# Two tiles' evaluations interleaved with the brackets on ScalarE and GpSimd, and a last norm whose root and shift are made per output group

## The chip, the cores and the metric

The kernel runs on one core of a Trainium2 chip. The metric is the device time of one execution in microseconds (us); the median of several runs counts. TensorE is PE in the profile (its weight loads are PEld), VectorE is DVE, ScalarE is ACT, GpSimd is POOL, and SyncE, which issues most transfers, is SP.

## What is computed

A graph layer on 2048 nodes with 256 features, in two steps; the adjacency has 2048 x 2048 entries.

```python
h = relu(layernorm(x))
S = adj + eye;  Rf = S / rowsum(S);  Rb = S / colsum(S)[:, None]
Xf = Xb = Xa = h;  Z = 0
for s in range(2):
    logits = (Xa @ W1) @ W2 @ (Xa @ W3).T
    # per row: keep the largest entries until their softmax sum reaches 0.9
    A = softmax(where(kept, logits, -inf))
    Xf = Rf @ Xf;  Xb = Rb @ Xb;  Xa = A @ Xa
    Z += Xf @ U1[s] + Xb @ U2[s] + Xa @ U3[s]
Y = h + Z
out = x + layernorm(Y) * gamma + beta
```

The kernel finds the cut of a row without sorting. It takes the exponentials of a row, guesses a threshold, measures how much mass lies above it, narrows a bracket around the wanted threshold, and then searches the few entries near it exactly.

## The kernel before, in words

The rows are cut into 16 tiles of 128 rows. Every engine has its own program, written out by hand, and the engines meet only at semaphores; an engine runs its instructions strictly in the order written, so the order in the source is the schedule. The step from about 560 us to the end is the second one (s = 1). There each tile u goes through this chain:

- PE writes the logits, DVE takes the row maximum (`row_maximum`, L1243), ACT the exponentials (`exponentials`, L983).
- POOL makes the first threshold (`grow` and `first_guess`, L418 to L434; the threshold itself is L431).
- Three evaluations on ACT (`evaluate(i, u)`, i = 0, 1, 2), each a `relu_sum` (L989) and a `sign_sum` (L997) over 2048 columns. After each one POOL runs `bracket_guess(i, u)` (sixteen small instructions from L279 to L310), which writes the next threshold `tr`. ACT's next evaluation of that tile waits for it; after the third, DVE's search does.
- DVE searches (`search_window`, first instruction L1254, last L1291), POOL judges (`judge`, L476 to L482), PE turns the flags (`turn_flags`, L724), DVE reads them (L1376) and masks the tile (`mask`, L1366 to L1393; the last pass is L1391).
- PE transposes the masked tile in four pieces (L780), ACT copies each piece from PSUM (`copy_pt`, L1009), PE multiplies (L794). Between tiles PE runs the adjacency products (L759 to L761), and DVE adds the results (`add_z` L1448, `read_acc` L1442 and L1443).
- The last norm of a tile: ACT sums the row (L1066), POOL divides by -256 (`set_mean`, L515), ACT sums the squares (L1071), POOL makes root and shift (`set_scale`, L522 to L524), ACT normalizes (L1076), DVE finishes a group of `OUT_ROWS` tiles (L1173 to L1175), SP stores it.

These run as a pipeline. All engines loop over n, and one pass is called slot n here. In slot n DVE reads the flags of tile n-4, takes the maximum of tile n, masks tile n-4, adds tile n-5 and searches tile n-2. PE turns the flags of tile n-4, and multiplies it. ACT evaluates tiles n-2 (third time), n-1 (second) and n (first), and copies tile n-4. POOL's order in slot n is: first bracket of n-1, mean and scale of the norm, third bracket of n-2, `grow` of n, second bracket of n-1, judge of n-3, first guess of n.

## Time and profile before

| | |
|---|---|
| median of 3 runs | 1004.78 us (1003.75 to 1005.34) |
| the profiled execution | 1003.5 us; span 999.9 us |
| PE busy | 837.7 us (84%) |
| DVE busy | 754.1 us (75%) |
| POOL busy | 557.0 us (56%) |
| ACT busy | 553.9 us (55%) |
| mean granted PE clock | 0.935 of 2.4 GHz |

The span runs from the first to the last instruction; 3.6 us of the execution lie around it. The busy shares are means over stages with different limits. The changed code runs from about 560 us on, so what counts is what each engine waits for there. A number in square brackets at the end of a timeline row is how long the engine stood idle before the instruction, and what it waited for. The clock is 1.0 at 2.4 GHz and 0.5 at 1.2 GHz; a window's mean mixes the two.

### The profile page before, as it was taken

The page shows a single profiled execution, that of the slowest core. Times are in us where ns is not written, and L with a number is a line of the kernel's source. Part 1 is how long each engine was busy: PE and PEld are TensorE (multiplying, and loading weights), DVE is VectorE, ACT ScalarE, POOL GpSimd, SP SyncE. Part 2 cuts the span into 40 slices and gives each one's busy share as a digit, 9 for nine tenths or more (in the row PEclk, how much of TensorE's full clock was granted, in tenths as well). Part 3 has the DMA queues.
Part 4 walks back from the last instruction along what each step waited for, and adds up shares of the span by engine and source line. Part 5 has one row for each costly group of instructions (what it writes and reads, how often), then busy time and mean ns, then how long its engine had stood idle before and what let it go on. Part 6 is the DMA issues. An engine that isn't in the chain of part 4 may idle for free. (4 is left out here: it accounts for less than half of the span.)

```text
span 999.9 us, 14247 instructions
## 1 busy us (share of the span) xinstructions
PE 837.7 (84%) x4326; PEld 701.5 (70%) x4326; DVE 754.1 (75%) x1966; ACT 553.9 (55%) x745; POOL 557.0 (56%) x1440
## 2 busy tenths in 40 slices
PE   0887999999999989899694888887789888879993
PEld 0776887878788878698684777666577666658772
DVE  6768899899989987343756887697878768779753
ACT  3365666666666663358654746557665655763203
POOL 3025445654566452156877577787777778776103
PEclk9977999999999999989897999998899888889997
DMA  5049667757776760000000412222211120722301
GB/s 177 1 139 282 175 216 200 237 184 217 204 232 191 201 195 6 1 1 1 1 1 1 178 75 85 86 85 84 86 50 44 76 85 9 256 85 76 114 22 43
DMA packets 25300, 109.99 MB, mean 110 GB/s; under 512 B 2944, under 2 KB 10880, under 8 KB 19072
## 3 DMA queue, kind: packets, MB, share of 16 engines
q1 hardware_dynamic: 22912, 92.23, 25.5%
q0 software_dynamic: 2304, 16.78, 8.7%
q8 instruction: 35, 0.57, 0.2%
q14 instruction: 49, 0.40, 0.1%
HBM read 73.35 MB, written 35.65 MB: 109 GB/s over the span
## 5 line engine op out<-in xcount | busy, mean ns | idle before, releaser
L1009 ACT COPY pt<-trp 128x512 f32<-128x512 f32 x128 | 72.3, 588 | 221.1 <-PE trp L780 195.0
L989 ACT ACTIVATE junk<-e,tr 128x2048 fp8e4<-128x2048 f32 x64 | 128.1, 2002 | 71.1 <-POOL tr L431 44.5
L794 PE MATMUL ms<-xa,pt 128*128 128x256 f32 x512 | 136.4, 420 | 33.1 <-ACT pt L1009 33.1
L794 PEld LDWEIGHTS ms<-xa,pt 128*128 128x128 f32 x512 | 104.7, 213 | 51.6 <-issue 37.0
L997 ACT ACTIVATE junk<-e,tr 128x2048 fp8e4<-128x2048 f32 x64 | 128.2, 2003 | 4.6
L794 PE MATMUL ms<-hy,pt 128*128 128x256 f32 x512 | 115.9, 379 | 0.8 <-ACT pt L1009 0.8
L1254 DVE SCALAR_TENSOR_TENSOR win<-e,tr 128x1024 f32<-128x1024 f32 x64 | 82.5, 1289 | 45.1 <-POOL tr L310 43.8
L1265 DVE MAX8 cand<-win 128x8 f32<-128x128 f32 x512 | 105.3, 279 | 2.2
L794 PEld LDWEIGHTS ms<-hy,pt 128*128 128x128 f32 x512 | 94.8, 190 | 13.4 <-issue 1.2
L780 PE MATMUL trp<-ident,e 128*128 128x128 f32 x512 | 75.2, 288 | 25.9 <-DVE p_inv L1393 24.4
L746 PE MATMUL acc<-h_split,st_hi 128*128 128x512 f32 x256 | 96.1, 414 | 0.0
L780 PEld LDWEIGHTS trp<-ident,e 128*128 128x128 f32 x512 | 64.8, 149 | 39.3 <-DVE p_inv L1393 28.7
L1370 DVE MATCH_REPLACE8 e<-ties,e 128x2048 f32<-128x2048 f32 x36 | 81.9, 2276 | 0.0
L1391 DVE SCALAR_TENSOR_TENSOR e<-e,t_star 128x2048 f32<-128x2048 f32 x32 | 75.6, 2362 | 7.7 <-issue 5.7
L1243 DVE TENSOR_REDUCE neg_max<-lg 128x1 f32<-128x2048 f32 x32 | 73.0, 2280 | 9.4 <-PE lg L706 9.4
L476 POOL TENSOR_SCALAR cut<-found 128x1 f32<-128x1 f32 x32 | 11.5, 359 | 110.5 <-DVE pick L1291 97.5
L747 PE MATMUL acc<-h_split,st_lo 128*128 128x256 f32 x256 | 72.6, 284 | 0.0
L983 ACT ACTIVATE e<-lg,neg_max 128x2048 f32<-128x2048 f32 x32 | 63.3, 1978 | 8.6 <-DVE neg_max L1243 8.6
L1248 DVE TENSOR_TENSOR st_lo<-trp,st_hi 128x512 fp32r<-128x512 f32 x64 | 43.6, 686 | 18.3 <-ACT st_hi L976 18.3
L705 PE MATMUL lg<-k_hi,q_both 128*128 128x512 f32 x128 | 54.7, 428 | 3.0 <-DVE k_lo L1211 1.7
L746 PEld LDWEIGHTS acc<-h_split,st_hi 128*128 128x128 f32 x256 | 49.7, 194 | 10.3
L976 ACT CAST st_hi<-trp 128x512 fp32r<-128x512 f32 x64 | 37.4, 586 | 32.5 <-PE trp L737 31.7
(229 smaller groups left out, 2119.5 us busy)
## 6 DMA issues: line engine op xcount, KB each, us to landing
s_rows<-in_adj_dram SPq DMA_DIRECT2D x16, 1024.0 KB, 8.8
st_store<-st_hi SPq DMA_DIRECT2D x32, 512.0 KB, 3.1
st_store<-st_lo SPq DMA_DIRECT2D x32, 512.0 KB, 4.1
colacc<-in_adj_dram POOLq DMA_DIRECT2D x16, 1024.0 KB, 11.1
st_even<-st_store SPq DMA_DIRECT2D x8, 2048.0 KB, 8.1
st_odd<-st_store SPq DMA_DIRECT2D x8, 2048.0 KB, 8.1
x_in<-in_x_dram SPq DMA_DIRECT2D x2, 1024.0 KB, 7.1
x_again<-in_x_dram SPq DMA_DIRECT2D x1, 2048.0 KB, 11.7
```

The costliest lines, as they stand in the source:

```text
L746: nc.tensor.matmul(acc[:, :], st_hi[:, half, b, :], h_split[:, j, :], start=(j == 0), stop=False)
L747: last = nc.tensor.matmul(acc[:, 0:D], st_lo[:, half, b, :], h_split[:, j, 0:D], start=False, stop=(j == NT - 1))
L780: last = nc.tensor.transpose(trp[j % 2][:, b * P:(b + 1) * P], e[:, a % NK, cols], ident[:, :])
L794: last = nc.tensor.matmul(ms[:, 0:D], pt[:, j % 2, b, :], rhs[:, i, :], start=(i == 0), stop=(i == NT - 1))
L989: nc.scalar.activation(junk[:, :], e[:, k, :], ACT.Relu, bias=tr[:, k, 0:1], scale=-1.0, accum_out=gs[:, k, 0:1], saturate=False).then_inc ...
L997: nc.scalar.activation(junk[:, :], e[:, k, :], ACT.Sign, bias=tr[:, k, 0:1], scale=-1.0, accum_out=gs[:, k, 1:2], saturate=False).then_inc ...
L1009: nc.scalar.copy(pt[:, j % 2, :, :], trp[j % 2][:, :]).then_inc(pt_copied, 1)
L1243: V.tensor_reduce(neg_max[:, k:k + 1], lg[:, :], AX_X, ALU.max, negate=True).then_inc(max_done, 1)
L1254: yield h, V.scalar_tensor_tensor(win[:, :], part, threshold, part, op, ALU.mult, accum_out=sc[:, sums + h:sums + h + 1])
L1265: last = V.max(cand[:, h * NSEG // 2 + i, :], win[:, i * P:(i + 1) * P])
L1370: yield V.match_replace(row, ties[:, 8 * i:8 * i + 8], row, 0.0)
L1391: seq.step(V.scalar_tensor_tensor(e[:, k, :], e[:, k, :], t_star[:, k:k + 1], e[:, k, :], ALU.is_ge, ALU.mult, accum_out=p_sum[:, k:k + 1]))
```

## The change

It has two parts.

Part 1 reorders the slots. On ACT, slot n was: third evaluation of n-2, second of n-1, copies 0 and 1 of tile n-4, exponentials of n, copies 2 and 3, first evaluation of n, last norm. It becomes: second evaluation of n-1, exponentials of n, last norm, first evaluation of n, copies 0 and 1, the relu half of the third evaluation of n-1, copy 2, its sign half, copy 3. On POOL the slot becomes: root and shift of the norm where a group is due, judge of n-3, `grow` and first guess of n, then the second bracket of n-1, the first bracket of n, the third bracket of n-1. So the third evaluation of a tile comes one slot earlier, and ahead of the loop ACT gets `evaluate(2, 3)` and POOL the brackets (0, 4) and (2, 3).

Part 2 changes the last norm. ACT's sum applies the factor -1/256 itself and writes `mean`, so `set_mean` and its semaphore go. Root and shift are made once for each output group (tiles 0 to 3, 4 to 7, 8 to 11, 12 to 14, and 15), and ACT normalizes a group in a row. The instructions of PE, DVE and SP keep their order.

```diff
-            def set_mean(a):
-                pool.wait_ge(y_summed, a + 1)
-                pool.tensor_scalar(mean[:, a:a + 1], y_sum[:, a:a + 1], -1.0 / D, None, ALU.mult).then_inc(mean_set, 1)
-
-            def set_scale(a):
-
-                col = slice(a, a + 1)
-                pool.wait_ge(y_squared, a + 1)
+            def set_scales(n):
+
+                first, last = OUT_ROWS[n]
+                cols = slice(first, last)
+                pool.wait_ge(y_squared, last)
...
             bracket_guess(1, 3)
+            bracket_guess(0, 4)
+            bracket_guess(2, 3)
             for n in range(5, NT + 8):
-                if live(n - 1):
-                    bracket_guess(0, n - 1)
-                if live(n - 7):
-                    set_mean(n - 7)
-                if live(n - 8):
-                    set_scale(n - 8)
-                if live(n - 2):
-                    bracket_guess(2, n - 2)
-                if live(n):
-                    grow(1, n)
-                if live(n - 1):
-                    bracket_guess(1, n - 1)
+                if n - 7 in LAST_OF:
+                    set_scales(LAST_OF.index(n - 7))
                 if live(n - 3):
                     judge(1, n - 3)
                 if live(n):
+                    grow(1, n)
                     first_guess(1, n)
+                if live(n - 1):
+                    bracket_guess(1, n - 1)
+                if live(n):
+                    bracket_guess(0, n)
+                if live(n - 1):
+                    bracket_guess(2, n - 1)
...
+            def last_norm(n):
+                if n - 7 in LAST_OF:
+                    normalize(LAST_OF.index(n - 7))
+                if live(n - 7):
+                    sum_squares(n - 7)
+                if live(n - 6):
+                    sum_rows(n - 6)
...
             evaluate(0, 4)
+            evaluate(2, 3)
             for n in range(5, NT + 8):
                 a = n - 4
-                if live(n - 2):
-                    evaluate(2, n - 2)
                 if live(n - 1):
                     evaluate(1, n - 1)
+                if n > 5 and live(n):
+                    exponentials(1, n)
+                last_norm(n)
+                if live(n):
+                    evaluate(0, n)
                 if live(a):
                     copy_pt(NT + a, 0)
                     copy_pt(NT + a, 1)
-                if n > 5 and live(n):
-                    exponentials(1, n)
+                if live(n - 1):
+                    relu_sum(1, 2, n - 1)
                 if live(a):
                     copy_pt(NT + a, 2)
+                if live(n - 1):
+                    sign_sum(1, 2, n - 1)
+                if live(a):
                     copy_pt(NT + a, 3)
-                if live(n):
-                    evaluate(0, n)
-                if live(n - 8):
-                    normalize(n - 8)
-                if live(n - 7):
-                    sum_squares(n - 7)
-                if live(n - 6):
-                    sum_rows(n - 6)
```

In the rows that follow, lines of the changed kernel are a few lower: relu and sign halves are L984 and L992 there, copies L1004, exponentials L978, the norm's three L1061, L1066 and L1073, a bracket's first instruction L278.

ACT, one full slot of the loop, before: first evaluation, norm, third and second evaluation, copies, exponentials, copies.

```order
L989 ACTIVATE junk,gs<-e,tr 128x2048
L997 ACTIVATE junk,gs<-e,tr 128x2048
L1076 ACTIVATE hy<-hy,sq_sum,rstd 128x256
L1071 ACTIVATE y_junk,sq_sum<-hy,mean 128x256
L1066 ACTIVATE y_junk,y_sum<-hy 128x256
L989 ACTIVATE junk,gs<-e,tr 128x2048
L997 ACTIVATE junk,gs<-e,tr 128x2048
L989 ACTIVATE junk,gs<-e,tr 128x2048
L997 ACTIVATE junk,gs<-e,tr 128x2048
L1009 COPY pt<-trp 128x512 x2
L983 ACTIVATE e,full<-lg,neg_max 128x2048
L1009 COPY pt<-trp 128x512 x2
```

The same engine, one full slot of the changed kernel (no group of the norm is due in it).

```order
L984 ACTIVATE junk,gs<-e,tr 128x2048
L992 ACTIVATE junk,gs<-e,tr 128x2048
L978 ACTIVATE e,full<-lg,neg_max 128x2048
L1066 ACTIVATE y_junk,sq_sum<-hy,mean 128x256
L1061 ACTIVATE y_junk,mean<-hy 128x256
L984 ACTIVATE junk,gs<-e,tr 128x2048
L992 ACTIVATE junk,gs<-e,tr 128x2048
L1004 COPY pt<-trp 128x512 x2
L984 ACTIVATE junk,gs<-e,tr 128x2048
L1004 COPY pt<-trp 128x512
L992 ACTIVATE junk,gs<-e,tr 128x2048
L1004 COPY pt<-trp 128x512
```

All four copies now stand behind the first evaluation of tile n, and the last two behind halves of the third evaluation of tile n-1.

POOL, from the end of one slot into the next, before: judge, first guess, then the bracket that waits for the evaluation just released (`mass_done0`). The names in brackets are the semaphores waited for; `pool_seq` is POOL's own.

```order
L476 TENSOR_SCALAR cut<-found 128x1 [waits pool_seq,found_set,guess_set2]
L477 TENSOR_SCALAR guess_pad<-above,target 128x1
L478 TENSOR_SCALAR guess_pad<-found,t_star,guess_pad 128x1 [waits pool_seq]
L480 TENSOR_SCALAR guess_pad<-found,guess_pad 128x1 [waits pool_seq]
L482 TENSOR_SCALAR flag<-guess_pad,cut 128x1 [waits pool_seq]
L429 TENSOR_TENSOR guess_pad<-full,expo 128x1 [waits pool_seq,exp_done,flag_set]
L430 TENSOR_TENSOR guess_pad<-guess_pad,grown 128x1 [waits pool_seq]
L431 TENSOR_SCALAR tr<-guess_pad 128x1 [waits pool_seq]
L432 TENSOR_SCALAR tail<-full 128x1
L279 TENSOR_SCALAR guess_pad<-gs 128x1 [waits mass_done0,pool_seq,guess_set0]
```

The same engine and place in the changed kernel: judge, `grow`, first guess, then a bracket that waits for an evaluation released a slot earlier (`mass_done1`).

```order
L475 TENSOR_SCALAR cut<-found 128x1 [waits pool_seq,found_set,window_set]
L476 TENSOR_SCALAR guess_pad<-above,target 128x1
L477 TENSOR_SCALAR guess_pad<-found,t_star,guess_pad 128x1 [waits pool_seq]
L479 TENSOR_SCALAR guess_pad<-found,guess_pad 128x1 [waits pool_seq]
L481 TENSOR_SCALAR flag<-guess_pad,cut 128x1 [waits pool_seq]
L419 TENSOR_SCALAR guess_pad<-neg_max,pre_guess 128x1 [waits max_done,pool_seq,pre_set,flag_set]
L421 TENSOR_TENSOR grown<-euler,guess_pad 128x1 [waits pool_seq]
L428 TENSOR_TENSOR guess_pad<-full,expo 128x1 [waits pool_seq,exp_done]
L429 TENSOR_TENSOR guess_pad<-guess_pad,grown 128x1 [waits pool_seq]
L430 TENSOR_SCALAR tr<-guess_pad 128x1 [waits pool_seq]
L431 TENSOR_SCALAR tail<-full 128x1
L278 TENSOR_SCALAR guess_pad<-gs 128x1 [waits mass_done1,pool_seq,guess_set0]
```

The bracket of tile n, which needs the evaluation just released, moved behind a whole bracket of tile n-1.

ACT, the end of the program, before: each tile's norm is followed by the next tile's sums.

```order
L1076 ACTIVATE hy<-hy,sq_sum,rstd 128x256
L1071 ACTIVATE y_junk,sq_sum<-hy,mean 128x256
L1066 ACTIVATE y_junk,y_sum<-hy 128x256
L1076 ACTIVATE hy<-hy,sq_sum,rstd 128x256
L1071 ACTIVATE y_junk,sq_sum<-hy,mean 128x256
L1076 ACTIVATE hy<-hy,sq_sum,rstd 128x256
```

The same place in the changed kernel.

```order
L1066 ACTIVATE y_junk,sq_sum<-hy,mean 128x256
L1061 ACTIVATE y_junk,mean<-hy 128x256
L1073 ACTIVATE hy<-hy,sq_sum,rstd 128x256 x3
L1066 ACTIVATE y_junk,sq_sum<-hy,mean 128x256
L1073 ACTIVATE hy<-hy,sq_sum,rstd 128x256
```

Tiles 12 to 14 are normalized together, between the row sum and the squares of tile 15.

## Rows read from the trace of the kernel before

**Rows 1.** Busy time by engine in one slot: window, length, busy (instructions), PEclk, DMA.
```profile
762.60:792.00 29.40, 24.54 (x107) 19.72 (x106) 22.50 (x61) 18.17 (x23) 21.67 (x60) 0.88 0.20 72
```

**Rows 2.** Waits from 605 to 900 us: waiter, releaser, sum, times, longest.
```profile
POOL guess_pad L279 <- ACT junk L997: 42.6, 10, 4.3
ACT junk L989 <- POOL tr L431: 37.1, 10, 5.3
DVE win L1254 <- POOL tr L310: 36.6, 9, 6.3
```

**Rows 3.** Timeline of POOL through one slot: start, duration, instruction, idle before.
```profile
759.74 0.30 POOL L476 TENSOR_SCALAR cut<-found 128x1 f32<-128x1 f32 x1
...
762.58 0.23 POOL L431 TENSOR_SCALAR tr<-guess_pad 128x1 f32<-128x1 f32 x1
...
767.37 0.19 POOL L279 TENSOR_SCALAR guess_pad<-gs 128x1 f32<-128x1 f32 x1 [4.26 <-ACT junk L997]
...
770.83 2.48 POOL L402 TENSOR_TENSOR guess_pad<-guess_pad,minus_one 128x1 f32<-128x1 f32 x1
...
774.01 0.24 POOL L515 TENSOR_SCALAR mean<-y_sum 128x1 f32<-128x1 f32 x1
...
775.41 0.19 POOL L279 TENSOR_SCALAR guess_pad<-gs 128x1 f32<-128x1 f32 x1
...
789.05 0.30 POOL L476 TENSOR_SCALAR cut<-found 128x1 f32<-128x1 f32 x1
```

**Rows 4.** Timeline of DVE: one mask to the next, and one mask pass later.
```profile
658.43 2.36 DVE L1391 SCALAR_TENSOR_TENSOR e<-e,t_star 128x2048 f32<-128x2048 f32 x1
...
662.96 1.28 DVE L1254 SCALAR_TENSOR_TENSOR win<-e,tr 128x1024 f32<-128x1024 f32 x1 [0.45 <-POOL tr L310]
...
682.29 2.35 DVE L1391 SCALAR_TENSOR_TENSOR e<-e,t_star 128x2048 f32<-128x2048 f32 x1
...
770.53 2.35 DVE L1391 SCALAR_TENSOR_TENSOR e<-e,t_star 128x2048 f32<-128x2048 f32 x1
```

**Rows 5.** Timelines of DVE, ACT and PE in the slot of rows 3.
```profile
763.25 2.27 DVE L1243 TENSOR_REDUCE neg_max<-lg 128x1 f32<-128x2048 f32 x1
...
778.33 1.07 ACT L1009 COPY pt<-trp 128x512 f32<-128x512 f32 x2
779.29 1.98 ACT L983 ACTIVATE e<-lg,neg_max 128x2048 f32<-128x2048 f32 x1
783.70 0.58 ACT L1009 COPY pt<-trp 128x512 f32<-128x512 f32 x1 [2.34 <-PE trp L780]
787.78 0.58 ACT L1009 COPY pt<-trp 128x512 f32<-128x512 f32 x1 [3.50 <-PE trp L780]
...
779.06 3.75 PE L794 MATMUL ms<-xa,pt 128*128 128x256 f32 x8 [4.82 <-ACT pt L1009]
...
791.13 0.38 PE L724 MATMUL trp<-ident,flag 128*1 128x128 f32 x2
```

**Rows 6.** Timelines of ACT, POOL and DVE where the loop begins (tile 1, slot 5).
```profile
574.68 1.07 ACT L1009 COPY pt<-trp 128x512 f32<-128x512 f32 x2
...
577.49 1.35 POOL L420 TENSOR_SCALAR guess_pad<-neg_max,pre_guess 128x1 f32<-128x1 f32 x1
...
589.27 0.27 DVE L1376 TENSOR_REDUCE worst<-trp 1x1 int32<-1x128 f32 x1
```

**Rows 7.** Timelines of PE, DVE and ACT at the end of the program.
```profile
979.34 3.62 PE L794 MATMUL ms<-xa,pt 128*128 128x256 f32 x16
...
980.76 1.23 DVE L1173 TENSOR_TENSOR hy<-hy,gb 128x1024 f32<-128x1024 f32 x1 [14.62 <-ACT hy L1076]
...
985.52 0.48 DVE L1443 SCALAR_TENSOR_TENSOR hy<-acc,d_b,hy 128x256 f32<-128x256 f32 x1
...
991.77 0.49 ACT L1071 ACTIVATE y_junk<-hy,mean 128x256 fp8e4<-128x256 f32 x1
...
996.67 0.42 DVE L1175 TENSOR_TENSOR hy<-hy,x_again 128x256 f32<-128x256 f32 x1
```

More of the change, by code:

```diff
@@ L56 @@
 FLAG_ROUND = 11
+LAST_OF = [last for _, last in OUT_ROWS]
 BISECT = 44
@@ L199, in gnn_kernel @@
         expo, _ = sb("expo", [P, STEPS])
-        rowsum, o = sb("rowsum", [P, NT])
-        y_sum = at("y_sum", [P, NT], F32, o)
+        rowsum, _ = sb("rowsum", [P, NT])
         sq_sum, _ = sb("sq_sum", [P, NT])
@@ L222, in gnn_kernel @@
         x_again_loaded, stored = sem("x_again_loaded"), sem("stored")
-        y_summed, mean_set, y_squared, scale_set, y_normed = (sem("y_summed"), sem("mean_set"), sem("y_squared"),
-                                                              sem("scale_set"), sem("y_normed"))
+        y_summed, y_squared, scale_set, y_normed = sem("y_summed"), sem("y_squared"), sem("scale_set"), sem("y_normed")
         s_loaded = [sem("s_loaded0"), sem("s_loaded1")]
@@ L512, in _ @@
                     add_columns(n)
-            def set_mean(a):
-                pool.wait_ge(y_summed, a + 1)
-                pool.tensor_scalar(mean[:, a:a + 1], y_sum[:, a:a + 1], -1.0 / D, None, ALU.mult).then_inc(mean_set, 1)
-            def set_scale(a):
-                col = slice(a, a + 1)
-                pool.wait_ge(y_squared, a + 1)
+            def set_scales(n):
+                first, last = OUT_ROWS[n]
+                cols = slice(first, last)
+                pool.wait_ge(y_squared, last)
                 seq.settle()
-                seq.step(pool.tensor_scalar(sq_sum[:, col], sq_sum[:, col], 1.0 / D, LN_EPS, ALU.mult, ALU.add))
-                seq.step(pool.tensor_tensor(rstd[:, col], sq_sum[:, col], power[:, 0:1], ALU.pow))
-                pool.tensor_tensor(sq_sum[:, col], mean[:, col], rstd[:, col], ALU.mult).then_inc(scale_set, 1)
+                seq.step(pool.tensor_scalar(sq_sum[:, cols], sq_sum[:, cols], 1.0 / D, LN_EPS, ALU.mult, ALU.add))
+                seq.step(pool.tensor_tensor(rstd[:, cols], sq_sum[:, cols], power[:, 0:last - first], ALU.pow))
+                pool.tensor_tensor(sq_sum[:, cols], mean[:, cols], rstd[:, cols], ALU.mult).then_inc(scale_set, 1)
             scale_y(0)
@@ L1065, in sum_rows @@
                 wait(act, y_summed, a)
-                nc.scalar.activation(y_junk[:, 0, :], hy[:, a, :], ACT.Copy, accum_out=y_sum[:, a:a + 1], saturate=False).then_inc(y_summed, 1)
+                nc.scalar.activation(y_junk[:, 0, :], hy[:, a, :], ACT.Copy, scale=-1.0 / D, accum_out=mean[:, a:a + 1], saturate=False).then_inc(y_summed, 1)
             def sum_squares(a):
-                act.wait_ge(mean_set, a + 1)
+                act.wait_ge(y_summed, a + 1)
                 wait(act, y_squared, a)
@@ L1072, in sum_squares, with normalize @@
                                      accum_out=sq_sum[:, a:a + 1], saturate=False).then_inc(y_squared, 1)
-            def normalize(a):
-                act.wait_ge(scale_set, a + 1)
-                nc.scalar.activation(hy[:, a, :], hy[:, a, :], ACT.Identity, bias=sq_sum[:, a:a + 1],
-                                     scale=rstd[:, a:a + 1]).then_inc(y_normed, 1)
+            def normalize(n):
+                first, last = OUT_ROWS[n]
+                act.wait_ge(scale_set, n + 1)
+                for a in range(first, last):
+                    nc.scalar.activation(hy[:, a, :], hy[:, a, :], ACT.Identity, bias=sq_sum[:, a:a + 1],
+                                         scale=rstd[:, a:a + 1]).then_inc(y_normed, 1)
+            def last_norm(n):
[5 more added lines that the diff above has]
+                    sum_rows(n - 6)
             exponentials(1, 0)
```

## The prediction

> **What bounds the kernel now.** I read four views in this order: busy time by engine in one slot, the sums of waits, the timeline of one slot on each engine, and the timeline of the end. The first says that no engine is full: a slot takes 29.3 us, and in a window of 29.4 us around it PE is busy for 24.5, DVE for 22.5, POOL for 21.7 and ACT for 18.2 [rows 1]. So a ring of waits sets the pace. The sums of waits name it [rows 2]: POOL's bracket waited ten times for ACT's evaluation (4.26 us each, 42.6 in all), ACT's evaluation waited for POOL's first guess (37.1 in all), and DVE's search waited nine times for POOL's threshold (36.6 in all). POOL's timeline closes the ring [rows 3]. The first guess is out at 762.81, ACT evaluates at once, and POOL stands still until 767.37. Then it works without a gap until the next guess. From judge to judge are 759.74 to 789.05, 29.3 us, of which 25.05 are POOL's own work and 4.26 the evaluation. Two engines work by turns, and DVE comes out of it late, since its search needs the third bracket of the same slot.
>
> **Part 1, the slots.** After the first guess POOL no longer turns to the bracket that needs this evaluation. It first takes the second bracket of tile n-1, whose evaluation ACT did at the start of the slot. A bracket took 6.6 us (767.37 to 774.01), and two with `grow` 13.6 (775.41 to 789.05), some 5.8 each [rows 3]; the evaluation takes 4.3 (4.56 from the guess to the bracket, with the hand-overs). So the 4.26 are covered; if that cover goes, they come back. The third evaluation and its bracket come a slot earlier, so that the threshold is there when DVE comes to its search. What then is late next? I work out the shortest slot by each engine.
>
> - DVE: one mask to the next took 23.86 us in a slot where the search waited only 0.45 [rows 4]. That leaves 23.4.
> - POOL: 29.3 minus 4.26 minus the norm's four instructions, 1.40 (774.01 to 775.41, [rows 3]), plus a quarter of about 1.1 for the group's three: 23.9.
> - PE: 29.3 minus the 4.82 it stood idle, minus half of the 3.75 that 8 matmul records took right after that gap [rows 5]. At the end 16 such records took 3.62 [rows 7], so those 8 ran at half pace, the 1.2 GHz level; the slot's mean granted clock was 0.88 [rows 1]. That gives 22.6.
> - ACT: 18.2 busy [rows 1].
> - The ring that is left, through all four: row maximum 2.27 after a flag read of 0.27, exponentials 2.2 with their accumulator, judge and first guess 3.07 (759.74 to 762.81; judge can run beside the exponentials, which leaves about 1.4), evaluation and hand-overs 4.56, then from the first copy to the turned flags 12.8 (778.33 to 791.13) [rows 3, 5]. The sum is 23.5 to 25.2.
>
> Four numbers lie within 2 us. I take DVE's 23.4 and nothing for the rest, since DVE has 0.45 to 6.3 us of search wait in nine of these slots and all of it must go before another engine can be late. So the gain is the row of DVE's wait: **36.6 us**. Its bounds are 36.6 and 36.6 minus ten slots times 1.8 (the ring's upper end), 18.6.
>
> The halves of the third evaluation stand between the copies. Before, ACT waited 2.34 and 3.50 us for PE ahead of copies 2 and 3 [rows 5]. The relu and the sign half are 2.2 and 2.1 us long and fit into these gaps, so I charge nothing; without the gaps it would be 4.3 a slot. But the relu half also waits for the second bracket, begun right after the first guess. Evaluation and two copies (1.07) take 5.4 of its 5.8 to 6.6 us, so up to 1.2 may show, which the bounds above hold.
>
> The price is at the first turn of the loop. Before, the copies of tile 1 began at 574.68, right behind the evaluations, and DVE read the flags of tile 2 at 589.27 [rows 6]. Now these copies stand behind the first evaluation of tile 5, whose guess comes after judge and `grow`. The last bracket ahead of the loop ends at 577.4 as before. Then come `grow` (1.35 for the first of its two instructions, some 2.1 in all, [rows 6]), judge and first guess 3.07 [rows 3], and about 1.1 of holding by DVE's search: the guess is out at 583.7, evaluated at 588.0. The copies begin 13.4 us later than before. Some of it is slack, as nothing shows DVE short of work before 589. I take **+12.0 us**, with bounds of 6 and 13.4. It is paid once: in later slots the copies are late by the same amount against a start that has moved too.
>
> **Part 2, the last norm.** In the loop its POOL instructions count as in the sum above. ACT's norm instructions keep their number. The factor rides on an instruction that is there anyway: 0. The gain is at the end. Before, DVE's finish of tiles 8 to 11 sat in its queue at 980.76 behind a norm that ACT reached only after the last tile's copies (14.62 us idle), and the last `add_z` behind it; PE's last product was ready at 982.96, so DVE came about 1.4 us late to it [rows 7]. In the changed order that norm stands ahead of those copies. Then, from DVE's last `read_acc` at 986.0 to its last instruction at 997.09, are 11.1 us [rows 7]. In these POOL makes root and shift of tiles 13 and 14 one by one, and the squares of tile 15 start only at 991.77. Now the row sum of tile 15 comes at once (0.6 by my estimate), then three norms of about the 0.49 that the squares take, then its squares: they start at about 988.2, 3.6 us earlier. Together **-5.0 us**, bounds 2 and 6.5.
>
> **The sum.** -36.6 + 12.0 - 5.0 = -29.6. The profiled execution's 1003.5 becomes 973.9. That execution lies 1.3 below the median of the runs, 1004.78; against the median it is **975.2 us**.
>
> **A rule weighed against the trace.** The row first: POOL's `pow` on one column began at 770.83, 0.3 us after DVE's mask pass, took 2.48 us, and ended 0.4 after that pass did (770.53 to 772.88) [rows 3, 4]. So POOL is held while DVE runs the pass. The Trainium skill (SBUF — State Buffer, the part on the shared port pair) says that a DVE instruction with two SBUF inputs and a GpSimd instruction that reads SBUF exclude each other for the whole instruction, and by that rule, the trace agrees. It speaks against this change: a POOL without pauses meets more of DVE's passes. By the sum without it POOL has room in its 23.9; by the rule it loses some.
>
> **Rivals.**
> A. POOL becomes the bound. The mechanism is the holding just shown. In the slot of rows 3, one mask pass and two search passes (1.28 each) can hold it, 4.9 us at most; the 25.05 us of work contain about 2 for the mask pass and some of the search. If 0.8 to 1.3 of the search's 2.6 come on top, a slot takes 24.7 to 25.2 instead of 23.4. That is 1.3 to 1.8 times ten, 13 to 18 us less gain: 988 to 993. For it: the four floors are so close. Against: part of the holds is in POOL's floor already.
> B. The first turn costs little, as PE and DVE catch up in the following slots. Then 6 instead of 12, and the tail at its best: 967 to 969. For it: PE's floor of 22.6 lies under DVE's. Against: DVE's does not, and lost DVE time has nothing to be made up from.
> C. The reorder does not do what it says: the ring closes again through another pair, and a slot stays at 29.3. Then 12 for the start and -5 for the end remain: 1012, slower. A mechanism for this is the copies: if PE's pieces come so late that ACT's relu and sign halves no longer fall into gaps, each slot's ring is 25.2 + 4.3 = 29.5. It decides from a plain slot of about 26.4 us: from there ten slots lose the 29.6 that the sum gains. Against it: the gaps of 2.34 and 3.50 us before copies 2 and 3 are made by PE's own order, which stays.
> D. Something between A and C, a slot of 25.2 to 26.4: 993 to 1004.8, still faster or the same.
>
> **How the numbers follow.** Forecast (a slot of 23.1 to 24.4): 0.65. A: 0.17. B: 0.08. C: 0.05. D: 0.05. The forecast's own range is 970 to 985. For 8 in 10 I take in B and most of A: 965 to 990. A measurement of this kernel tells about 0.2% (2 us) from no change. Slower by more is C with 0.04, the same 0.02 (the rest of C and the edge of D), faster 0.94.
>
> **What would show it.** Right: POOL's bracket no longer waits over 4 us for the sign half in each slot; DVE's waits for POOL's threshold fall from 36.6 to under 5 in all; masks of tiles without extra work follow each other by 23 to 24.5 us; the flag read of tile 2 stands near 601 instead of 589; granted clock up, as PE's gap of 4.8 us shrinks; about 7.5 us from the last `read_acc` to DVE's last instruction. Wrong: DVE idle before its flag read by several us in each slot (the ring through PE and ACT), or POOL busy for over 24 us a slot with DVE still waiting for a threshold (A). The forecast is most in danger where a small wait appears in every one of the ten slots: 1 us there is 10 in the end.

## The result, and the profile after

| | before | after |
|---|---|---|
| median | 1004.47 us (4 runs, 1003.75 to 1005.34) | 974.01 us (4 runs, 972.58 to 977.64) |
| profiled execution | 1003.5 us, span 999.9 | 972.58 us, span 969.2 |
| ratio, 95% interval | | 0.9702 [0.9674, 0.973] |
| PE, DVE, POOL, ACT busy | 837.7, 754.1, 557.0, 553.9 us | 825.6, 753.3, 535.1, 552.8 us |
| mean granted PE clock | 0.935 | 0.950 |

The forecast was 975.2 us, and 973.9 for the profiled execution. DVE and ACT are busy as long as before. PE runs the same matmuls, more of them at the higher clock. POOL has 21.9 us less: 49 instructions fewer by part 2, and less time in which DVE holds it (below). The rest of the gain is in the waits. The line numbers of the changed kernel differ a little: DVE's mask pass is L1395, its search L1258, its flag read L1380; POOL's bracket runs from L278 to L309, the judge is L475, the first guess L430, the group's root and shift are L518 to L520.

The best ruler is DVE's mask pass, one per tile. The table gives its start, read from DVE's timelines. Nothing had moved at tile 1.

| tile | 1 | 2 | 3 | 6 | 9 | 12 | 15 | last DVE instruction ends |
|---|---|---|---|---|---|---|---|---|
| before | 570.1 | 596.8 | 624.7 | 717.9 | 799.8 | 894.0 | 956.5 | 997.1 |
| after | 570.1 | 608.4 | 632.3 | 714.2 | 785.9 | 868.0 | 931.1 | 966.5 |
| after minus before | 0 | +11.7 | +7.7 | -3.7 | -13.9 | -25.9 | -25.4 | -30.6 |

So the first turn lost 11.7 us, the ten slots from tile 2 to tile 12 won 37.6, tiles 12 to 15 gave back 0.5, and the end won 5.2. That is 30.6, and the spans differ by 30.7.

The sums of waits from 605 to 900 us of the changed kernel (waiter, releaser, sum, times, longest):

```profile
POOL guess_pad L278 <- issue: 28.5, 4, 15.5
...
ACT junk L984 <- POOL tr L309: 19.6, 13, 4.1
...
ACT junk L984 <- POOL tr L430: 5.6, 8, 1.1
...
POOL guess_pad L428 <- ACT e L978: 2.9, 4, 1.0
DVE hy L1446 <- PE acc L756: 2.7, 5, 0.7
...
DVE worst L1380 <- PE trp L719: 0.9, 2, 0.6
```

Of the three rows of [rows 2] two are gone and one has shrunk. DVE has no wait for POOL's threshold at all in this stretch (36.6 before). POOL's ten waits for the sign half (42.6) became four of another kind, each of which follows a slot in which DVE makes an extra cut and takes some 29.4 us anyway (the longest, 15.5, is that of the last tiles). ACT waits for the first guess 5.6 us instead of 37.1, and now 19.6 for the brackets' thresholds, which costs nothing as long as ACT has room. The whole program's row of DVE's search tells the same: the idle time before it fell from 45.1 to 8.8 us.

```profile
L1258 DVE SCALAR_TENSOR_TENSOR win<-e,tr 128x1024 f32<-128x1024 f32 x64 | 82.6, 1291 | 8.8 <-POOL tr L309 7.3
```

POOL's timeline from one judge to the next, to be laid beside [rows 3]:

```profile
756.60 0.30 POOL L475 TENSOR_SCALAR cut<-found 128x1 f32<-128x1 f32 x1
...
760.56 0.22 POOL L430 TENSOR_SCALAR tr<-guess_pad 128x1 f32<-128x1 f32 x1
760.87 0.22 POOL L431 TENSOR_SCALAR tail<-full 128x1 f32<-128x1 f32 x1
761.27 0.19 POOL L278 TENSOR_SCALAR guess_pad<-gs 128x1 f32<-128x1 f32 x1 [0.18 <-POOL tail L431]
...
762.12 2.39 POOL L290 TENSOR_SCALAR guess_pad<-tr,tail 128x1 f32<-128x1 f32 x1
764.50 0.29 POOL L291 TENSOR_SCALAR guess_pad<-tr,tail 128x1 f32<-128x1 f32 x1
```

Between guess and bracket there are now 0.18 us instead of 4.26. The next judge begins at 780.43, 23.83 us after this one, against 29.3 before, and POOL does not pause longer than those 0.18 us in between. DVE in the same slot:

```profile
754.54 0.27 DVE L1380 TENSOR_REDUCE worst<-trp 1x1 int32<-1x128 f32 x1
754.75 2.27 DVE L1247 TENSOR_REDUCE neg_max<-lg 128x1 f32<-128x2048 f32 x1
...
762.06 2.38 DVE L1395 SCALAR_TENSOR_TENSOR e<-e,t_star 128x2048 f32<-128x2048 f32 x1
...
765.61 0.48 DVE L1446 SCALAR_TENSOR_TENSOR hy<-acc,d_f,hy 128x256 f32<-128x256 f32 x1 [0.56 <-DVE hy L1452]
```

DVE goes from search to flag read to row maximum without a gap. Its one pause in the slot is the 0.56 us ahead of `read_acc` (L1446), the place where it waits for PE's adjacency product in the row `PE acc` above. In the two plain slots in which it waits nowhere, DVE takes 23.3 us. Busy time by engine in a stretch of one plain slot, beside [rows 1] (window, length, PE, PE weight loads, DVE, ACT, POOL, clock, DMA share, GB/s):

```profile
761.00:785.00 24.00, 22.76 (x109) 18.14 (x108) 22.57 (x61) 17.84 (x23) 20.55 (x56) 1.00 0.24 88
```

DVE is full to 94%, and the granted clock is 1.00, the 2.4 GHz level, where it was 0.88. PE's wait in front of the eight matmuls that follow the copies fell from 4.82 to 0.37 us, and these eight take 1.97 instead of 3.75:

```profile
766.16 1.97 PE L789 MATMUL ms<-xa,pt 128*128 128x256 f32 x8 [0.37 <-ACT pt L1004]
```

The loss is at the first turn. POOL, ACT, PE and DVE there (their rows merged by time):

```profile
583.61 0.23 POOL L430 TENSOR_SCALAR tr<-guess_pad 128x1 f32<-128x1 f32 x1
...
583.93 2.00 ACT L984 ACTIVATE junk<-e,tr 128x2048 fp8e4<-128x2048 f32 x1 [9.23 <-POOL tr L430]
...
588.24 1.07 ACT L1004 COPY pt<-trp 128x512 f32<-128x512 f32 x2
...
588.97 3.73 PE L789 MATMUL ms<-xa,pt 128*128 128x256 f32 x8 [14.98 <-ACT pt L1004]
...
600.95 0.28 DVE L1380 TENSOR_REDUCE worst<-trp 1x1 int32<-1x128 f32 x1 [11.53 <-PE trp L719]
```

The end of the program, beside [rows 7], DVE and then ACT:

```profile
940.64 1.22 DVE L1177 TENSOR_TENSOR hy<-hy,gb 128x1024 f32<-128x1024 f32 x1
...
957.61 0.48 DVE L1452 SCALAR_TENSOR_TENSOR hy<-ms,p_inv,hy 128x256 f32<-128x256 f32 x1 [13.24 <-PE ms L789]
...
958.72 0.48 DVE L1447 SCALAR_TENSOR_TENSOR hy<-acc,d_b,hy 128x256 f32<-128x256 f32 x1
...
966.03 0.43 DVE L1179 TENSOR_TENSOR hy<-hy,x_again 128x256 f32<-128x256 f32 x1
```
```profile
959.65 1.57 ACT L1073 ACTIVATE hy<-hy,sq_sum,rstd 128x256 f32<-128x256 f32 x3
961.12 0.49 ACT L1066 ACTIVATE y_junk<-hy,mean 128x256 fp8e4<-128x256 f32 x1
```

The finish of tiles 8 to 11 no longer stands in DVE's queue behind a late norm, so DVE is there when the last product is ready. From the last mask to the last `read_acc` it takes 28.1 us instead of 29.5, and from there to the last instruction 7.3 instead of 11.1.

### The profile page after: what moved, and what is told of

Same layout as the page of the kernel before. It is cut to its first block and busy times, and to the rows that moved or that the text cites. A ratio compares the mean times of both kernels' runs of the same rounds, so it can differ in the third digit from the quotient of the medians.

```text
span 969.2 us, 14141 instructions
## 1 busy us (share of the span) xinstructions
PE 825.6 (85%) x4326; PEld 691.4 (71%) x4326; DVE 753.3 (78%) x1966; ACT 552.8 (57%) x745; POOL 535.1 (55%) x1391
## 3 DMA queue, kind: packets, MB, share of 16 engines
q1 hardware_dynamic: 22912, 92.23, 25.9%
## 5 line engine op out<-in xcount | busy, mean ns | idle before, releaser
L1004 ACT COPY pt<-trp 128x512 f32<-128x512 f32 x128 | 72.3, 588 | 200.8 <-PE trp L775 167.6
L984 ACT ACTIVATE junk<-e,tr 128x2048 fp8e4<-128x2048 f32 x64 | 128.3, 2004 | 51.3 <-POOL tr L309 35.6
L789 PE MATMUL ms<-xa,pt 128*128 128x256 f32 x512 | 127.5, 398 | 22.5 <-ACT pt L1004 22.4
L992 ACT ACTIVATE junk<-e,tr 128x2048 fp8e4<-128x2048 f32 x64 | 128.3, 2004 | 3.5
L789 PEld LDWEIGHTS ms<-xa,pt 128*128 128x128 f32 x512 | 97.4, 199 | 40.5 <-issue 23.2
L789 PEld LDWEIGHTS ms<-hy,pt 128*128 128x128 f32 x512 | 94.8, 190 | 13.4 <-issue 1.2
L775 PE MATMUL trp<-ident,e 128*128 128x128 f32 x512 | 73.1, 283 | 27.7 <-DVE p_inv L1397 26.3
L775 PEld LDWEIGHTS trp<-ident,e 128*128 128x128 f32 x512 | 63.0, 146 | 40.6 <-DVE p_inv L1397 30.7
L1258 DVE SCALAR_TENSOR_TENSOR win<-e,tr 128x1024 f32<-128x1024 f32 x64 | 82.6, 1291 | 8.8 <-POOL tr L309 7.3
L475 POOL TENSOR_SCALAR cut<-found 128x1 f32<-128x1 f32 x32 | 12.7, 396 | 126.7 <-DVE pick L1295 93.3
L1395 DVE SCALAR_TENSOR_TENSOR e<-e,t_star 128x2048 f32<-128x2048 f32 x32 | 75.3, 2354 | 7.9 <-issue 5.9
L978 ACT ACTIVATE e<-lg,neg_max 128x2048 f32<-128x2048 f32 x32 | 63.3, 1977 | 24.3 <-issue 14.9
L971 ACT CAST st_hi<-trp 128x512 fp32r<-128x512 f32 x64 | 37.4, 587 | 32.5 <-PE trp L732 31.7
```

The lines of the kernel that those rows point to most:

```text
L775: last = nc.tensor.transpose(trp[j % 2][:, b * P:(b + 1) * P], e[:, a % NK, cols], ident[:, :])
L789: last = nc.tensor.matmul(ms[:, 0:D], pt[:, j % 2, b, :], rhs[:, i, :], start=(i == 0), stop=(i == NT - 1))
L984: nc.scalar.activation(junk[:, :], e[:, k, :], ACT.Relu, bias=tr[:, k, 0:1], scale=-1.0, accum_out=gs[:, k, 0:1], saturate=False).then_inc ...
L992: nc.scalar.activation(junk[:, :], e[:, k, :], ACT.Sign, bias=tr[:, k, 0:1], scale=-1.0, accum_out=gs[:, k, 1:2], saturate=False).then_inc ...
L1004: nc.scalar.copy(pt[:, j % 2, :, :], trp[j % 2][:, :]).then_inc(pt_copied, 1)
L1258: yield h, V.scalar_tensor_tensor(win[:, :], part, threshold, part, op, ALU.mult, accum_out=sc[:, sums + h:sums + h + 1])
```

## The experiments

The runs of before beside these gave medians of 1004.99 us (the first four), 1004.65 (the next four) and 1004.83 (the last four). Diffs are against the changed kernel unless it says otherwise.

**One part alone.** The two parts touch different functions, so each can be put alone on the kernel before.

`e1_reorder_only` is part 1, the slot order, with the norm left as it was. Against the kernel before:

```diff
+            bracket_guess(0, 4)
+            bracket_guess(2, 3)
             for n in range(5, NT + 8):
-                if live(n - 1):
-                    bracket_guess(0, n - 1)
...
+                if live(n):
+                    bracket_guess(0, n)
+                if live(n - 1):
+                    bracket_guess(2, n - 1)
```

> Part 1 alone: the new slots on ACT and POOL, with the last norm of the kernel before (mean, root and shift per tile on POOL). Theory (the prediction's sum): the slots give the gain, so first turn +12, search waits -36.6 and nothing at the end except that the finish of tiles 8 to 11 no longer waits; 1004.5 - 24.6 - 1.4 = about 978, and POOL's four norm instructions (1.4 us a slot) cost nothing since DVE sets the slot. Rival (POOL sets the slot now): 1.1 us a slot more on POOL is paid in each plain slot, some seven of ten, so 8 us more than that, about 986, and the masks of plain slots stand 24.5 to 25 us apart instead of 23.3 to 24.0.

978.98 us (976.16 to 980.43), ratio 0.9734 [0.9705, 0.9763]. The number is about that of the theory, but the trace puts it elsewhere. The theory had nothing at the end but the 1.4 us of the late finish. From the last mask to the last DVE instruction are 40.6 us before, 36.0 with part 1 alone and 35.4 with both: the order alone wins 4.6 of the 5.2. In the new slot the norm stands ahead of the copies, so even one by one it is done in time. The squares of tile 15 started 2.6 us behind the last `read_acc` (5.8 before, 1.9 after):

```profile
967.32 0.49 ACT L1072 ACTIVATE y_junk<-hy,mean 128x256 fp8e4<-128x256 f32 x1
```

What part 2 adds to part 1 lies in the slots. From tile 1's mask to tile 12's are 301.7 us here and 297.9 in the changed kernel: one plain slot took 24.5 us instead of 23.8 and one with an extra cut 32.5 instead of 29.4. That is 3.8, and 0.6 at the end. So the theory's "cost nothing" for POOL's four norm instructions is wrong, and the rival's 8 us are too many: with them POOL takes 25.1 to 25.4 us from judge to judge in plain slots, but most masks stand as far apart as in the changed kernel. DVE feels it only when POOL has fallen behind far enough. `e2_norm_only` is part 2 alone, against the kernel before:

```diff
-                if live(n - 7):
-                    set_mean(n - 7)
-                if live(n - 8):
-                    set_scale(n - 8)
+                if n - 8 in LAST_OF:
+                    set_scales(LAST_OF.index(n - 8))
```

> Part 2 alone: the slots of the kernel before, root and shift per output group, the factor in ACT's sum. Theory: in the kernel before POOL is in the ring that sets the slot, so 1.1 us less of POOL work in a slot shortens each of the ten slots by up to 1.1, and the end gives 4 to 5: 1004.5 - 11 - 4 = about 989. Rival (only the end counts, the slots are set by something else): 1000, and the masks stand as far apart as before (28.8 and 29.3 in the slots without extra work).

995.55 us (991.22 to 997.78), ratio 0.9895 [0.9859, 0.9932]. Its waits from 605 to 900 us:

```profile
POOL guess_pad L278 <- ACT junk L991: 42.6, 10, 4.3
...
DVE win L1258 <- POOL tr L309: 27.8, 8, 5.2
```

The gain of 9.4 us lies between the theory's 15 and the rival's 4. The ring stands as before, with 42.6 us, but DVE's wait is 27.8 instead of 36.6. From tile 1's mask to tile 12's are 315.5 us instead of 323.9, and the end is 1.7 shorter (38.9 against 40.6). So part 2 alone is worth more than the 5 us that it was given, and most of it in the slots: POOL's four norm instructions lay in the ring, 1.4 us a slot, wherever the ring was the bound. At the end the groups do shorten the stretch behind the last `read_acc`, to 7.0 us from 11.1 (7.9 with the order alone, 7.3 with both), but the finish of tiles 8 to 11 still comes late, and DVE with it:

```profile
977.23 1.23 DVE L1177 TENSOR_TENSOR hy<-hy,gb 128x1024 f32<-128x1024 f32 x1 [17.01 <-ACT hy L1072]
```

Order and groups win the same stretch there, so their gains do not add up; only the order also brings DVE to it in time.

**What sets the slot now.** One extra instruction of 1.22 us a slot on DVE, and two `pow` on one column (1.2 us together) a slot on POOL, each in the kernel before and in the changed one. Both write where nothing is read any more, and nothing of the computation is left out.

```diff
                 read_acc(1, n - 5)
+                seq.step(V.max(cand[:, 0, :], win[:, :]))
```
```diff
                     judge(1, n - 3)
+                    for _ in range(2):
+                        seq.step(pool.tensor_tensor(guess_pad[:, 15:16], euler[:, :], minus_one[:, :], ALU.pow))
```

> The kernel before with the same instruction on DVE. Theory: the search there waits 0.45 to 6.3 us in nine slots, so the addition vanishes in the wait, except at the end: 0 to 4 us more, 1004 to 1008. Rival (the waits seen there are not slack): 12 or more, 1016.

> The changed kernel with one more instruction on DVE ahead of each search (the largest eight of 1024 numbers, about 1.1 to 1.3 us, result unused), 16 times. Theory (DVE sets the slot now): each is paid, 11 to 13 slots times 1.2, 13 to 16 us more: 987 to 990. Rival (POOL or the ring through PE and ACT sets it): DVE has room, under 5 us more: 974 to 979.

> The kernel before with the same two instructions on POOL. Theory (POOL and ACT's evaluation make the ring there): each is paid in ten slots, 1.3 times 10 = 13 us more, 1017 to 1018. Rival (POOL is not in the ring): 1004 to 1006.

> The changed kernel with two more pow instructions of one column on POOL behind each judge (about 1.3 us together, result unused), 14 times. Theory (DVE sets the slot by 0 to 0.5 us over POOL): POOL is then over DVE in the plain slots, where 0.8 to 1.3 is paid, while the slots with extra cuts on DVE absorb it: 4 to 10 us more, 978 to 984. Rival (POOL sets the slot alone): 14 times 1.3, 18 us more, 992. Rival (POOL has ample room): 974.

| | kernel before | changed kernel |
|---|---|---|
| as it is | 1004.65 us | 974.0 us |
| DVE + 1.22 a slot | 1005.35, ratio 1.0007 [0.9992, 1.0022] | 984.08, ratio 0.9788 [0.9753, 0.9822] |
| POOL + 1.2 a slot | 1021.18, ratio 1.0156 [1.0124, 1.0187] | 981.21, ratio 0.9753 [0.9722, 0.9785] |

By the medians DVE's time was free before and POOL's cost all of itself (+16.5 us, 3 more than forecast). After, DVE's costs 10 (13 to 16 forecast) and POOL's 7 (4 to 10 forecast). The traces say where. This table has the growth of three stretches, from mask to mask, over the same kernel without the addition:

| | tile 1 to 2 | tile 2 to 12 | tile 12 to 15 |
|---|---|---|---|
| before, DVE + 1.22 | +0.1 | +0.3 | +3.7 |
| before, POOL + 1.2 | 0.0 | +15.6 | +1.5 |
| changed, DVE + 1.22 | +2.5 | +9.7 | +3.4 |
| changed, POOL + 1.2 | +2.5 | +7.9 | 0.0 |

So in the ten slots of the kernel before, DVE's time is free indeed. Its median hides the 3.7 us from tile 12 on, where DVE alone sets the slot: that execution reached tile 1 1.7 us earlier and had 1.5 us less outside its span, for reasons that the runs do not show. The same holds for DVE + 1.22 in the changed kernel, where 15.5 us are there from tile 1 on.

In the ten slots of the changed kernel neither engine pays in full, 9.7 and 7.9 against ten times 1.2 to 1.5. Three plain slots in a row (tiles 6 to 9), the first right behind a slot with an extra cut, show why. First the distance of the masks, then POOL's from judge to judge beside them:

| | masks | POOL |
|---|---|---|
| changed kernel | 24.01, 23.86, 23.83 | 24.15, 23.83, 24.17 |
| `e1_reorder_only` | 24.01, 23.87, 24.47 | 25.18, 25.41, 25.13 |
| changed, POOL + 1.2 | 24.22, 24.57, 26.90 | 25.17, 25.01, 25.41 |
| changed, DVE + 1.22 | 24.60, 24.63, 24.61 | 24.44, 24.59, 24.62 |

With POOL 1.0 to 1.6 us a slot slower in `e1_reorder_only`, the first two slots are the same to 0.01 us. So POOL does not set them: it has a lead, which the slots with extra cuts give back to it, and pays only when the lead is gone. What stands between these slots and DVE's 23.3 is DVE's wait for PE, 0.56 to 0.62 us in each (flags in the first, `acc` in the other two). With more work on DVE this wait is filled first, which is why 0.6 to 0.8 of the 1.22 are paid.

With that work on DVE a plain slot went from 23.9 to 24.6 only, while the slots from tile 12 on, where POOL has less to do, went from 22.0 to 23.2, all of the instruction. With more work on POOL the delay does not come to DVE through the threshold, as it did before, but through judge and flags. The waits from 605 to 900 us of `pool_more_after`:

```profile
DVE worst L1382 <- PE trp L721: 21.3, 7, 14.0
```

Its longest, 14.0, is the first turn (11.5 in the changed kernel, the 2.5 of the table). The other six are 7.3 us in all, where the changed kernel has 0.9; they are most of the 7.9. (The profiled execution, 985.81 us, is the slowest of its four; the median of 981.21 has less.) With more on DVE the same view shows POOL waiting for ACT's exponentials, which wait for DVE's row maximum, ten times instead of four:

```profile
POOL guess_pad L428 <- ACT e L978: 10.1, 10, 1.0
```

**The copies as the price of the first turn.** `e3_first_copies` puts the copies of tile 1 back ahead of the first evaluation of tile 5, in slot 5 alone.

```diff
+                if n == 5:
+                    for j in range(4):
+                        copy_pt(NT + a, j)
+                    evaluate(0, n)
+                    evaluate(2, n - 1)
+                    continue
```

> The changed kernel, but in the first slot of the loop (n = 5) ACT copies tile 1's four pieces ahead of the first evaluation of tile 5, as the kernel before did. Theory (the prediction's step on the first turn: the copies behind the first evaluation cost the 12 us): flags of tile 2 are read near 589 again, and the kernel is 8 to 12 us faster, 962 to 966. Rival (the first turn is the filling of a deeper pipeline: by the time of the next slot POOL must have done a third bracket more, and the guess of tile 6 comes no earlier): the flags of tile 2 come at 589, but the mask of tile 3 stands where it stood (632), and the time is that of the changed kernel, 974, within 2 us.

973.81 us (973.03 to 975.85), ratio 0.9685 [0.9663, 0.9708], against 974.01 for the changed kernel: no gain, as the rival said. The copies stood at 575.04 again and the mask of tile 2 at 597.1, where before had it. Yet the mask of tile 3 came at 632.8, as in the changed kernel (632.3). DVE:

```profile
597.13 2.36 DVE L1401 SCALAR_TENSOR_TENSOR e<-e,t_star 128x2048 f32<-128x2048 f32 x1
...
625.29 0.28 DVE L1386 TENSOR_REDUCE worst<-trp 1x1 int32<-1x128 f32 x1 [11.32 <-PE trp L719]
```

and ACT with PE one slot on:

```profile
608.41 2.00 ACT L984 ACTIVATE junk<-e,tr 128x2048 fp8e4<-128x2048 f32 x1 [6.90 <-POOL tr L430]
...
612.73 1.07 ACT L1004 COPY pt<-trp 128x512 f32<-128x512 f32 x2
...
613.46 3.57 PE L789 MATMUL ms<-xa,pt 128*128 128x256 f32 x8 [11.74 <-ACT pt L1004]
```

The same wait moved on by one slot. In the new order the copies of tile n-4 follow the first guess of tile n (583.61 to 588.24 at tile 5); in the old one they went 14 us ahead of it (574.68 against 588.80). This shift is paid once: in slot 5 in the changed kernel, in slot 6 here. What can be shortened is the time until the first guesses are out.

**Filling the pipeline earlier.** That is tried by `e8_fill_one` (only `evaluate(0, 4)` moved) and `e9_fill`:

```diff
             bracket_guess(1, 3)
-            bracket_guess(0, 4)
             bracket_guess(2, 3)
+            bracket_guess(0, 4)
...
             evaluate(1, 3)
+            evaluate(0, 4)
             v_rounds(15, 16)
+            evaluate(2, 3)
             for j in range(4):
...
             exponentials(1, 5)
-            evaluate(0, 4)
-            evaluate(2, 3)
```

> The changed kernel with one evaluation of the filling earlier: ACT does the first evaluation of tile 4 right behind the second of tile 3, ahead of the last products' copies, instead of behind tile 5's exponentials, where POOL stood idle 8.3 us for it (565.54). Theory (the 12 us of the first turn are the filling of a pipeline that is deeper on POOL): POOL gets its bracket earlier and the mask of tile 2 comes 2 to 4 us earlier, the whole 970 to 972. Rival (the first turn is set by PE's copies, or the added work ahead of the last products delays them by 4.3): 974 to 978.

> As the run before, and the third evaluation of tile 3 too goes ahead of the copies of tile 0, with POOL's brackets in that order (third bracket of tile 3, first of tile 4). Theory (filling): the mask of tile 1 comes 5 to 7 us later, that of tile 2 about 6 us earlier, and the gain stays to the end: 966 to 969, so that about half of the first turn's 12 us is won back. Rival (PE's work for tile 0 is what the first turn waits for): 980, since copies come 8.6 us later.

In `e8_fill_one` only this line is moved:

```diff
             evaluate(1, 3)
+            evaluate(0, 4)
             v_rounds(15, 16)
...
             exponentials(1, 5)
-            evaluate(0, 4)
```

`e8_fill_one`: 971.24 us (970.19 to 973.38), ratio 0.9676 [0.9662, 0.9689]. `e9_fill`: 966.32 us (964.49 to 967.43), ratio 0.9614 [0.9601, 0.9627], the fastest of all. The first guess of tile 5 came at 583.6 (changed), 579.9 (e8) and 575.5 (e9); the mask of tile 3 at 632.3, 629.4 and 627.0; the medians are 974.0, 971.2 and 966.3. In `e9_fill` the loss is taken in smaller pieces. DVE:

```profile
572.59 0.48 DVE L1452 SCALAR_TENSOR_TENSOR hy<-ms,p_inv,hy 128x256 f32<-128x256 f32 x1 [5.20 <-PE ms L789]
...
578.42 2.37 DVE L1395 SCALAR_TENSOR_TENSOR e<-e,t_star 128x2048 f32<-128x2048 f32 x1
...
603.74 2.35 DVE L1395 SCALAR_TENSOR_TENSOR e<-e,t_star 128x2048 f32<-128x2048 f32 x1
...
627.03 2.35 DVE L1395 SCALAR_TENSOR_TENSOR e<-e,t_star 128x2048 f32<-128x2048 f32 x1
```

The mask of tile 1 is 8.3 us later than in the changed kernel (5 to 7 expected), that of tile 2 4.7 earlier (6 expected) and that of tile 3 5.3 earlier. The gap of 11.53 before the flag read is gone. At the last DVE instruction the two traces are 5.4 us apart, the medians 7.7: the trace of the changed kernel is its fastest execution, that of `e9_fill` its slowest.

**The halves between the copies.** `e4_copies_last` takes the third evaluation out of the gaps: both halves first, then copies 2 and 3. `e10_fill_copies` is the same edit on `e9_fill`.

```diff
                     relu_sum(1, 2, n - 1)
-                if live(a):
-                    copy_pt(NT + a, 2)
                 if live(n - 1):
                     sign_sum(1, 2, n - 1)
                 if live(a):
+                    copy_pt(NT + a, 2)
                     copy_pt(NT + a, 3)
```

> The changed kernel with copy 2 behind the sign half of the third evaluation as well, so that both halves stand together and copies 2 and 3 follow. Theory: copy 2 comes up to 2.1 us later in each slot; the ring through copies and flags has about 1 us of room against DVE, so 0 to 1 us a slot, 974 to 984. Rival (ACT's gaps ahead of copies 2 and 3 take any order): 974, within 2. Rival (the ring is at its limit): 2.1 us in each of eleven slots, 997.

> As the run before, with copies 2 and 3 behind both halves of the third evaluation. That order made no difference alone (972.8 against 974.0). Theory: the time of the run before, within 1 us. Rival (with less waiting elsewhere the ring through the copies shows): 3 to 10 us more.

`e4_copies_last`: 972.76 us (972.34 to 975.52), ratio 0.9685 [0.9659, 0.9712], no loss. `e10_fill_copies`: 969.35 us (968.27 to 973.18), ratio 0.9659 [0.9644, 0.9674], 3 us slower than `e9_fill`. Its tile 2 is masked 1.6 us earlier and its last instruction ends 1.0 later, so 2.6 us are lost on the way. The waits from 605 to 900 us name PE, first `e9_fill`, then `e10_fill_copies`:

```profile
PE ms L789 <- ACT pt L1004: 5.3, 11, 0.8
```
```profile
PE ms L789 <- ACT pt L1004: 11.8, 15, 2.3
```

So the split costs nothing, and with the loss of the first turn partly gone it is worth some 3 us by the medians.

**POOL held by DVE.** The rule weighed in the prediction is tried with its own control. `dve_hold_before` adds to the kernel before an instruction with two SBUF inputs in the place where `dve_more_before` had one with a single input, of the same 1.2 us. It multiplies a scratch tile whose content is spent by then; nothing is left out.

```diff
                 read_acc(1, n - 5)
+                seq.step(V.scalar_tensor_tensor(win[:, :], win[:, :], 1.0, win[:, :], ALU.mult, ALU.mult))
```

> The kernel before with one more instruction on DVE ahead of each search, of the same form and length as the search's own pass (1024 elements, two inputs in SBUF, 1.28 us, result unused). The one with a single input and about the same length changed nothing (+0.7). Theory (POOL is held while DVE runs an instruction with two SBUF inputs): POOL, which sets the pace there, loses about 1.1 us in each slot, 8 to 14 us more: 1013 to 1018. Rival (POOL's long instructions have another cause, such as fetching): +0 to 2, 1005 to 1007.

1017.28 us (1016.71 to 1021.71), ratio 1.014 [1.012, 1.016]: +12.5 us, against +0.7 for the instruction with one input. POOL's root of the norm, 0.57 us in most of its 16 turns, began inside the added instruction and took 1.56:

```profile
781.38 1.21 DVE L1522 SCALAR_TENSOR_TENSOR win<-win 128x1024 f32<-128x1024 f32 x1
```
```profile
781.47 1.56 POOL L523 TENSOR_TENSOR rstd<-sq_sum,power 128x1 f32<-128x1 f32 x1
```

Not all of the 12.5 us is the holding. From tile 12 on both additions cost DVE itself the same (3.8 and 3.7 us). In the ten slots, where DVE has slack, the one with two inputs costs 9.4 us and the one with a single input 0.3: that difference is what the ring pays because POOL stands still. By the Trainium skill (SBUF — State Buffer, the part on the shared port pair), such a DVE instruction and a GpSimd instruction that reads SBUF exclude each other for the whole instruction, and here the two runs and the row agree.

## Why the prediction came out as it did

**The bound before: right.** The ring of POOL and ACT set the pace: the same 1.2 us a slot cost 15.6 us on POOL in the ten slots and 0.3 on DVE.

**The slots, -36.6: measured -37.6.** DVE's whole search wait went, and POOL's wait for the sign half with it. The step beside it missed, though: "I take DVE's 23.4 and nothing for the rest". The plain slots came out at 23.9, 24.0, 23.9 and 23.8 us; slots of 23.3 were seen only right after one with an extra cut. DVE's own 23.3 to 23.4 was right, but the nothing beside it was half a microsecond: DVE's wait for PE's product or the flags. It looks like POOL's floor of 23.9, which POOL does reach, but `e1_reorder_only` has the same slots with a slower POOL. PE, forecast at 22.6 us a slot, was busy for 22.76 of 24.00 us, and its pauses in these three slots, but for one of 6.1 behind the extra cut, are 0.3 to 0.6 us each. Whether PE's own work or the copies in front of it make that wait stays open, as no run took work from PE. The total does not show it: the sum went by the wait and not by the floors, and DVE's waits for PE add up to 3.4 us between the masks of tiles 2 and 12, where they were 3.8 before.

Rival A had the mechanism, but neither its size nor its direction: POOL is held in nearly every slot by a mask pass (2.39 us at 762.12), and its plain slot is 23.8, not 24.7 to 25.2, since the holds were already in the 25.05 us from which the floor was worked out. In that slot POOL's instructions without the norm's four add up to 20.8 us before and 20.8 after. The same goes for the prediction's "a POOL without pauses meets more of DVE's passes": over the whole program the order alone lowered POOL's busy time, with the same 1440 instructions, from 557.0 to 546.3 us. POOL's single instructions of over 1.2 us between 600 and 900 us, which the holding makes so long, add up to 40.9 us there instead of 51.9.

**The first turn, +12.0: measured +11.7.** Copies 13.6 us later (13.4 forecast) and the flag read at 600.95 (601 forecast). The size is right and the row that showed it is right. Wrong is that these copies in this slot are the price: with them back in their old place the same 11 us appeared one slot later. The cause, as far as the three runs show it, is the shift between the first guess of n and the copies of n-4 that the new order asks for in every slot; what was found free in it is how early the pipeline is filled. Rival B's "6 instead of 12" came about only where that was changed: 966.3 in `e9_fill`, and not by PE and DVE catching up.

**The end, -5.0: measured -5.2**, 1.4 (1.4 forecast) for the late `add_z` and 3.8 (3.6 forecast) for the norm. But the step booked it on part 2, on the groups: "then three norms of about the 0.49 that the squares take, then its squares". With part 1 alone 4.6 of the 5.2 are there, and the groups add 0.6. Groups alone would shorten the last stretch too, by 4.1 us, but DVE then comes 2.3 us later to it and 1.7 are left.

**Part 2 in the loop.** The 1.4 us of POOL's norm instructions were taken off POOL's floor, and "In the loop its POOL instructions count as in the sum above" gave them no term of their own. Measured, they are worth 3.8 us in the slots on top of part 1, and 8.4 without it. The sum did not suffer, as the wait that it rested on held both.

**The halves between the copies, 0: right**, by `e4_copies_last`, with 3 us in favour of the split in `e10_fill_copies`. **Rival C** did not come: no plain slot is over 24.0.

**The signs named ahead**: bracket wait 0.18 us (forecast: no longer over 4), DVE's threshold wait 0 (under 5), plain slots 23.3 to 24.0 (23 to 24.5), flag read 600.95 (near 601), clock 1.00 (up), last `read_acc` to the end 7.3 (about 7.5). The sign of a full POOL is half there: POOL hardly pauses (0.2 us a slot) in 23.8 to 24.2 us from judge to judge in three plain slots, but no DVE wait for a threshold goes with it.

**Open.** A version in which the copies stay ahead of the first evaluation in every slot, as before, with the brackets in the new order, was not tried. It would tell whether the shift can be had for nothing or is the price of the closed gap. Nor was less work on PE tried, which would tell what the last half microsecond of a plain slot is.

## What to carry to other kernels

Where two engines work by turns, alternate two tiles' work on them, and take the gain from the wait row of the engine that comes out late, not from the idle time of the two in the ring; then list every other engine's own time a slot, as the next bound is there at once. A deeper pipeline was paid once here, and the price did not hang on one misplaced step: moving that step back only moved the wait on by a slot, and what shortened it was to start the new order's first inputs earlier. Work on an engine's queue should be costed with what its neighbour does to it: a pass with two SBUF inputs on DVE is an instruction on POOL as well. And a change that moves the time ahead of the changed code can hide a cost in the median, so the stretches of the trace should be compared too.

## What the runs showed of the hardware

- A POOL instruction of 0.2 to 0.6 us took 2.39 us when it began with a DVE pass of 2.38 us with two SBUF inputs (762.12 to 764.51 against 762.06 to 764.44), and 1.56 beside one of 1.21. The DVE pass was hardly longer for it: 2.38 against 2.35 to 2.36 in the other rows. So here the cost falls on POOL.
- In ten slots in which DVE has slack, one such instruction of 1.2 us a slot cost 9.4 us, and one of the same length with a single input 0.3 (12.5 and 0.7 us in the medians). There it costs through the neighbour, not through its own engine.
- Root and shift for four columns cost POOL far less than four times one column: the `pow` took 1.02 us on four and 0.57 on one where nothing held it, and the two small ones 0.19 each, so a group's three are 1.4 us where four tiles' twelve would be 3.8.
- The clock went from 0.88 to 1.00 in a plain slot when PE's longest wait fell from 4.82 to 0.58 us. The eight matmuls behind the first copies then took 1.97 us instead of 3.75, though nothing in PE's own work had changed.
